# Attention with narrow diagonal key tiles packed into shared banks, and the loops over head groups written out

**Profile.** How to read it: one execution, slowest core, us unless ns; L and a number is a source line. 1 busy time by engine, 2 the same in 40 slices (tenths; PEclk the granted TensorE clock), 3 DMA queues, 4 the chain that set the end, 5 groups by cost and what they waited for, 6 DMA issues and landing times. The chain is left out here.

```text
span 325.7 us, 6702 instructions
## 1 busy us (share of the span) xinstructions
PE 275.2 (85%) x2176; PEld 154.9 (48%) x2176; DVE 128.5 (39%) x383; ACT 212.9 (65%) x320; POOL 157.4 (48%) x271
## 2 busy tenths in 40 slices
PE   4999198888878788887888986999998999999970
PEld 2454022222223232222313435765666999999960
DVE  0899300102002010200201446466435556888880
ACT  2021279898989989898998976652127566665620
POOL 5788323334242332425653230007787742777773
PEclk9999559999999999999999999999999999999996
DMA  5599958643919979400300000001149136000000
GB/s 149 197 379 342 349 172 296 198 158 84 270 46 230 70 186 121 121 8 27 104 1 2 2 1 0 2 1 50 54 49 282 47 79 195 29 31 29 19 14 0
DMA packets 37804, 35.77 MB, mean 110 GB/s; under 512 B 11172, under 2 KB 27431, under 8 KB 37778
## 3 DMA queue, kind: packets, MB, share of 16 engines
q1 hardware_dynamic: 36050, 32.38, 38.4%
q0 software_dynamic: 1728, 3.05, 2.9%
HBM read 20.03 MB, written 15.90 MB: 110 GB/s over the span
## 5 line engine op out<-in xcount | busy, mean ns | idle before, releaser
L712 ACT ACTIVATE p_sb<-ps_s 128x1024 f32<-128x1024 f32 (+1 forms) x192 | 140.6, 819 | 19.9 <-PE ps_s L649 18.5
L750 POOL TENSOR_SCALAR_AFFINE_SELECT p_sb<-p_sb 128x256 f32<-128x256 f32 x128 | 51.0, 408 | 96.8 <-ACT p_sb L712 95.5
L624 PE MATMUL ps_pv<-p_sb,v_st 128*32 128x512 f32 (+3 forms) x768 | 84.2, 511 | 6.2 <-DVE o_sb L768 3.9
L649 PE MATMUL ps_s<-qT,kT 32*128 32x512 f32 (+3 forms) x384 | 44.7, 455 | 20.5 <-ACT p_sb L712 16.0
L649 PEld LDWEIGHTS ps_s<-qT,kT 32*128 32x128 f32 x384 | 19.2, 188 | 77.6 <-ACT p_sb L712 70.4
L768 DVE COPY o_sb<-ps_pv 128x512 f32<-128x512 f32 x16 | 11.1, 692 | 68.9 <-PE ps_pv L624 68.9
L941 POOL DMA_INDIRECT expert_in<-rows,ex_slot_to x16 | 15.6, 972 | 30.0 <-DVE ex_slot_to L1345 25.4
L774 DVE RECIPROCAL inv<-ps_tr 128x16 f32<-128x16 f32 x16 | 4.1, 258 | 60.4 <-PE ps_tr L636 60.4
L624 PEld LDWEIGHTS ps_pv<-p_sb,v_st 128*32 128x32 f32 x768 | 15.4, 109 | 25.8 <-issue 9.9
L1210 ACT ACTIVATE v<-w_ug 128x1024 f32 x22 | 23.2, 1057 | 5.3 <-issue 5.3
L973 POOL DMA_INDIRECT out<-ex_normal,ex_ids_to x22 | 23.1, 1050 | 4.4 <-issue 4.4
(11 more groups left out here) (146 smaller groups left out, 362.4 us busy)
## 6 DMA issues: line engine op xcount, KB each, us to landing
qT<-q_parts SPq DMA_DIRECT2D x8, 512.0 KB, 4.3
kT<-k_parts SPq DMA_DIRECT2D x8, 512.0 KB, 6.0
q_parts<-parts SPq DMA_DIRECT2D x4, 512.0 KB, 5.3
k_parts<-parts SPq DMA_DIRECT2D x4, 512.0 KB, 6.3
w_ug<-in_L_ffn_Wu SPq DMA_DIRECT2D x1, 1792.0 KB, 8.7
w_ug<-in_L_ffn_Wg SPq DMA_DIRECT2D x1, 1792.0 KB, 10.8
expert_in<-zeros SPq DMA_DIRECT2D x1, 1408.0 KB, 16.0
sums<-zeros SPq DMA_DIRECT2D x1, 1408.0 KB, 15.6
```

The lines of the kernel that those rows point to most:

```text
L624: mm = pe.matmul(ps_pv[h * VW:(h + 1) * VW, q0:QC], m.v_st[b][:, kt, h, :], p_sb[:, j % P_SLOTS, h, q0:QC], start=j in CHUNK_START, stop=j ...
L649: mm = pe.matmul(ps_s[i % S_BUFS][:, h % 2, q0:QC], m.kT[b][rows, kt * P:(kt + 1) * P], m.qT[b][rows, c * QC + q0:(c + 1) * QC], start=Tru ...
L712: act.activation(p_sb[:, j % P_SLOTS, 2 * pair:2 * pair + 2, q0:QC], ps_s[i % S_BUFS][:, :, q0:QC], ACT.Exp, scale=SCALE)\
L750: pool.affine_select(out=block_, in_=block_, compare_op=ALU.is_ge, fill=0.0, base=0, pattern=[[0, 2], [1, P]], channel_multiplier=-1)\
```

**Old kernel.**

| | us |
|---|---|
| time, median of 3 runs | 330.07 |
| the profiled execution, its own time | 327.45 |
| its span in the profile | 325.7 |
| ScalarE busy in the span | 212.9 |
| TensorE busy in the span | 275.2 |

**Computes.**

```python
x = L0_attn_x                                   # [2, 1024, 128], float32
q, k, v = split(x @ W_qkv + b_qkv)              # 16 heads, dk = 8; q, k rotated (RoPE)
attn = einsum('bhqd,bhkd->bhqk', q, k) / sqrt(dk)
attn = softmax(attn + causal, axis=-1)          # causal: -inf above the diagonal
x = layernorm(x + (attn @ v) @ W_proj + b_proj)
x = layernorm(x + experts(x))
```

**Modification.** Each unit (a batch of a head group) has 9 groups in place of 12. Two narrow tiles on the diagonal whose widths sum to 512 columns share a group, also across the two query chunks, so that every exponential has 1024 columns, 144 in all in place of 192. A shared group is made by eight score matmuls and added by eight matmuls with the values; where its pieces belong to two chunks, the second piece is added one group later, with the first group of its own chunk. GpSimd masks each diagonal piece by an instruction of its own, so a group with two diagonal pieces has two per pair of heads. The slots of `p_sb` run on across turns, the lag of `turn_out` is 4 groups in place of 5, and the loops over the head groups are written out on TensorE, ScalarE, GpSimd and VectorE.

```diff
-KEY_ORDER = [[0, 3, 1, 2], [0, 7, 1, 6, 2, 5, 3, 4]]
-CHUNK_ORDER = (1, 0)
-KEY_GROUPS = [(b, c, kt) for b in range(B) for c in CHUNK_ORDER for kt in KEY_ORDER[c]]
...
+UNIT = [((1, 4),), ((1, 0),), ((1, 5), (1, 7)), ((1, 1),), ((1, 2),), ((1, 3),),
+        ((1, 6), (0, 2)), ((0, 0),), ((0, 1), (0, 3))]
+UNIT_ADDS = [((j, c, kt),) if len(UNIT[j]) == 1 else tuple((j, c_, kt_) for c_, kt_ in UNIT[j])
+             for j in range(len(UNIT)) for c, kt in UNIT[j][:1]]
+SHARED_ITEM = 6
+UNIT_ADDS[SHARED_ITEM] = ((SHARED_ITEM, 1, 6),)
+UNIT_ADDS[SHARED_ITEM + 1] = ((SHARED_ITEM + 1, 0, 0), (SHARED_ITEM, 0, 2))
...
+def place(c, kt):
+    at = 0
+    for c_, kt_ in next(pieces for pieces in UNIT if (c, kt) in pieces):
+        if (c_, kt_) == (c, kt):
+            break
+        at += QC - diagonal(c_, kt_)
+    return at, diagonal(c, kt), QC - diagonal(c, kt)
...
-    OUT_LAG = 5
+    OUT_LAG = 4
...
                 def add_pv(it, j):
...
-                    for h in range(GH):
-                        mm = pe.matmul(ps_pv[h * VW:(h + 1) * VW, q0:QC], m.v_st[b][:, kt, h, :],
-                                       p_sb[:, j % P_SLOTS, h, q0:QC], start=j in CHUNK_START,
-                                       stop=j in CHUNK_END)
+                    adds = UNIT_ADDS[j % UNIT_GROUPS]
+                    for n, (own_, c, kt) in enumerate(adds):
+                        at, q0, width = place(c, kt)
+                        slot = (it * GROUPS + b * UNIT_GROUPS + own_) % P_SLOTS
+                        for h in range(GH):
+                            mm = pe.matmul(ps_pv[h * VW:(h + 1) * VW, q0:QC], m.v_st[b][:, kt, h, :],
+                                           p_sb[:, slot, h, at:at + width],
+                                           start=j in CHUNK_START and n == 0,
+                                           stop=j in CHUNK_END and n == len(adds) - 1)
                     mm.then_inc(groups_done, 1)
...
                 def scores(it, j):
...
-                    for h in range(GH):
-                        i = 2 * j + h // 2
...
-                        if h % 2:
-                            mm.then_inc(scores_ready, 1)
+                    for n, (c, kt) in enumerate(UNIT[j % UNIT_GROUPS]):
+                        at, q0, width = place(c, kt)
+                        for h in range(GH):
+                            i = 2 * j + h // 2
...
+                            if h % 2 and n == len(UNIT[j % UNIT_GROUPS]) - 1:
+                                mm.then_inc(scores_ready, 1)
...
-                turn(0, None)
-                with pe.Fori(1, LAST_TURN) as it:
-                    turn(it, it - 1)
-                turn(LAST_TURN, LAST_TURN - 1, True)
+                for it in range(NG):
+                    turn(it, it - 1 if it else None, it == LAST_TURN)
...
-                            act.wait_ge(groups_done, it * GROUPS + j + 1)
+                            shared_slot = (j - P_SLOTS) % GROUPS % UNIT_GROUPS == SHARED_ITEM
+                            act.wait_ge(groups_done, it * GROUPS + j + 1 + shared_slot)
                         act.wait_ge(scores_ready, it * ITEMS + i + 1)
-                        act.activation(p_sb[:, j % P_SLOTS, 2 * pair:2 * pair + 2, q0:QC],
-                                       ps_s[i % S_BUFS][:, :, q0:QC], ACT.Exp, scale=SCALE)\
+                        act.activation(p_sb[:, (it * GROUPS + j) % P_SLOTS, 2 * pair:2 * pair + 2, :],
+                                       ps_s[i % S_BUFS][:, :, :], ACT.Exp, scale=SCALE)\
                             .then_inc(exps_done, 1)
-                with act.Fori(0, NG) as it:
+                for it in range(NG):
                     turn(it)
...
+                                for a in at:
+                                    pool.affine_select(out=heads[:, :, a:a + P], in_=heads[:, :, a:a + P],
...
+                                        .then_inc(masked, 1)
```

More of the change, by code:

```diff
@@ L64 @@
            if FINISH_LAG + k * (ROUTED - 1 - FINISH_LAG) // (ROUTED - 1) == i] for i in range(ROUTED)]
-KEY_ORDER = [[0, 3, 1, 2], [0, 7, 1, 6, 2, 5, 3, 4]]
-CHUNK_ORDER = (1, 0)
-KEY_GROUPS = [(b, c, kt) for b in range(B) for c in CHUNK_ORDER for kt in KEY_ORDER[c]]
[L73 to L76, removed]
+UNIT = [((1, 4),), ((1, 0),), ((1, 5), (1, 7)), ((1, 1),), ((1, 2),), ((1, 3),),
[5 more added lines that the diff above has]
+UNIT_ADDS[SHARED_ITEM + 1] = ((SHARED_ITEM + 1, 0, 0), (SHARED_ITEM, 0, 2))
+UNIT_GROUPS = len(UNIT)
+CHUNK_START = [b * UNIT_GROUPS + j for b in range(B) for j in (0, SHARED_ITEM + 1)]
+CHUNK_END = [b * UNIT_GROUPS + j for b in range(B) for j in (SHARED_ITEM, UNIT_GROUPS - 1)]
+OUT_CHUNK = [(b, c) for b in range(B) for c in (1, 0)]
+ITEMS = 2 * B * UNIT_GROUPS
 ROT = 4
@@ L90, in is_diagonal, with diagonals @@
     return kt >= TPC * c
-DIAGONAL_BEFORE = [2 * sum(is_diagonal(c, kt) for _, c, kt in KEY_GROUPS[:j])
-                   for j in range(len(KEY_GROUPS) + 1)]
+def place(c, kt):
[5 more added lines that the diff above has]
+    return at, diagonal(c, kt), QC - diagonal(c, kt)
+def diagonals(j):
+    return [place(c, kt)[0] for c, kt in UNIT[j % UNIT_GROUPS] if is_diagonal(c, kt)]
+DIAGONAL_BEFORE = [2 * sum(len(diagonals(i)) for i in range(j)) for j in range(B * UNIT_GROUPS + 1)]
 def count_from(start=0):
@@ L509, in attend @@
 def attend(nc, d, m, ctx):
-    GROUPS = len(KEY_GROUPS)
+    GROUPS = B * UNIT_GROUPS
     DIAGONALS = DIAGONAL_BEFORE[-1]
@@ L520, in attend @@
     LAST_TURN = NG - 1
-    OUT_LAG = 5
+    OUT_LAG = 4
     EARLY_AT = [CHUNK_END[EARLY - 1] + OUT_LAG + 1 + 2 * n for n in range(EARLY)]
-    BIAS_TURNS = [j for j, (b, c, kt) in enumerate(KEY_GROUPS) if not is_diagonal(c, kt)][:N // QC]
+    BIAS_TURNS = [j for j in range(GROUPS) if not diagonals(j)][:N // QC]
     with ExitStack() as own:
@@ L614, in add_pv @@
                 def add_pv(it, j):
-                    b, c, kt = KEY_GROUPS[j]
-                    q0 = diagonal(c, kt)
+                    b = j // UNIT_GROUPS
                     if j in CHUNK_START:
@@ L620, in add_pv @@
                     pe.wait_ge(exps_done, it * ITEMS + 2 * j + 2 + S_BUFS)
-                    if is_diagonal(c, kt):
+                    if diagonals(j):
                         pe.wait_ge(masked, it * DIAGONALS + DIAGONAL_BEFORE[j + 1])
-                    for h in range(GH):
-                        mm = pe.matmul(ps_pv[h * VW:(h + 1) * VW, q0:QC], m.v_st[b][:, kt, h, :],
-                                       p_sb[:, j % P_SLOTS, h, q0:QC], start=j in CHUNK_START,
-                                       stop=j in CHUNK_END)
+                    adds = UNIT_ADDS[j % UNIT_GROUPS]
[7 more added lines that the diff above has]
+                                           stop=j in CHUNK_END and n == len(adds) - 1)
                     mm.then_inc(groups_done, 1)
@@ L645, in scores @@
                     pe.wait_ge(exps_done, it * ITEMS + 2 * j + 2)
-                    for h in range(GH):
-                        i = 2 * j + h // 2
[L648 to L652, removed]
-                        if h % 2:
-                            mm.then_inc(scores_ready, 1)
+                    for n, (c, kt) in enumerate(UNIT[j % UNIT_GROUPS]):
+                        at, q0, width = place(c, kt)
+                        for h in range(GH):
+                            i = 2 * j + h // 2
+                            rows = slice(h * ROW_STEP, h * ROW_STEP + FEAT)
+                            mm = pe.matmul(ps_s[i % S_BUFS][:, h % 2, at:at + width],
+                                           m.kT[b][rows, kt * P:(kt + 1) * P],
+                                           m.qT[b][rows, c * QC + q0:(c + 1) * QC],
+                                           start=True, stop=True)
+                            if h % 2 and n == len(UNIT[j % UNIT_GROUPS]) - 1:
+                                mm.then_inc(scores_ready, 1)
                 def turn_att(n):
@@ L706, in turn @@
                         j, pair = i // 2, i % 2
-                        _, c, kt = KEY_GROUPS[j]
-                        q0 = diagonal(c, kt)
                         if pair == 0:
-                            act.wait_ge(groups_done, it * GROUPS + j + 1)
+                            shared_slot = (j - P_SLOTS) % GROUPS % UNIT_GROUPS == SHARED_ITEM
+                            act.wait_ge(groups_done, it * GROUPS + j + 1 + shared_slot)
                         act.wait_ge(scores_ready, it * ITEMS + i + 1)
-                        act.activation(p_sb[:, j % P_SLOTS, 2 * pair:2 * pair + 2, q0:QC],
-                                       ps_s[i % S_BUFS][:, :, q0:QC], ACT.Exp, scale=SCALE)\
+                        act.activation(p_sb[:, (it * GROUPS + j) % P_SLOTS, 2 * pair:2 * pair + 2, :],
+                                       ps_s[i % S_BUFS][:, :, :], ACT.Exp, scale=SCALE)\
                             .then_inc(exps_done, 1)
-                with act.Fori(0, NG) as it:
+                for it in range(NG):
```

(21 more changed lines are left out.)

**Effect.** New time over old: 0.9675, so faster.

The kernel takes 318.30 us (median of 4 runs, 317.6 to 320.1) in place of 329.74 us (median of the 4 runs of before beside it): the ratio is 0.9675, 95% interval 0.9616 to 0.9733, or 11.4 us. The profiled execution after the change has a span of 316.6 us, against 325.7 us before.

A forecast was written before the change was run, and what follows sets the result against it. ScalarE's exponentials were taken to set the attention stage's pace, TensorE as next limit. Eight units gain 11.6 us, the stage's end gives back about 1 us: 330.1 - 10.6, about 319.5 us, range 314.5 to 326.

The forecast's parts named there:

- The sum of a unit: Attention stage on ScalarE: a unit falls from 18.87 to 17.4 us, 8 x 1.45 = 11.6 us gained.
- the starts: ScalarE, narrow exponentials made wide: 17.15 us of exponentials per unit at 0.953 us each, 0.6 us less.
- the waits: ScalarE behind narrow tiles: three waits of 0.3 to 0.5 us, some 1.1 us per unit, lose their place.
- TensorE's work: TensorE in the steady attention stretch, the next limit: its 15.7 us of each unit stays, all matmuls kept.
- The prediction's way to a slower kernel: TensorE's small-matmul bursts and double-mask wait lose over 1.5 us more per unit, near 332 us; chance of slower 0.06.
- 0.3 us of waiting left in a unit: ScalarE waiting in each unit after the change: 0.3 us expected to remain, giving 17.4 us per unit.
- The end of the stage: End of the attention stage: gives back about 1 us, since the last group is wide and masked twice.
- The loops: Written-out loops: counted as nothing, since the sequence shows no gap where one turn follows another.

**Why the prediction held, and which of its terms did not.**

The forecast was a gain of 10.6 us, to 319.5 us. Measured are 318.3 us, a gain of 11.4 us. A unit in what follows is one batch of one head group; there are eight.

**The main cause: narrow exponentials no longer leave ScalarE waiting for scores.** With the narrow tiles packed but every shared exponential still issued in two pieces, so that there are 192 exponentials of the old shapes and loops written out, the attention stage took 142.3 us. With the same 192 exponentials and loops and the tiles in the old places it took 155.8 us. So the packing without fewer exponentials is worth 13.5 us of the stage, and dropping the 48 starts another 1.2 us (141.1 us).

The mechanism stands in the trace of the kernel before, behind a tile of 128 queries, whose exponentials have 256 columns:

```profile
117.78 0.64 PE L624 MATMUL ps_pv<-p_sb,v_st 128*32 128x256 f32 x8
...
118.52 0.51 PE L649 MATMUL ps_s<-qT,kT 32*128 32x512 f32 x4
...
119.07 1.02 ACT L712 ACTIVATE p_sb<-ps_s 128x1024 f32<-128x1024 f32 x1 [0.32 <-PE ps_s L649]
```

The scores of the next group start when the first exponential of this group has freed their buffers, here at 118.52 us, and 0.55 us later their exponential can start. In between ScalarE has only the second exponential of this group, about 0.3 us when it has 256 columns, so it waits 0.32 us. At full width the second exponential takes 0.9 us and covers the way. One row of the timeline of the kernel after the change, the scores of a shared bank:

```profile
103.82 0.51 PE L673 MATMUL ps_s<-qT,kT 32*128 32x256 f32 x8 [0.33 <-ACT p_sb L734]
```

These eight matmuls of 256 columns take 0.51 us, as four of 512 columns did, and ScalarE runs on through them without a wait.

The longest wait of a unit before, 0.48 us ahead of a tile of 256 queries, has another cause, again in the kernel before:

```profile
112.73 0.69 DVE L768 COPY o_sb<-ps_pv 128x512 f32<-128x512 f32 x1 [7.23 <-PE ps_pv L624]
...
113.65 1.06 PE L624 MATMUL ps_pv<-p_sb,v_st 128*32 128x512 f32 x8 [0.61 <-POOL p_sb L750]
...
114.64 0.39 PE L649 MATMUL ps_s<-qT,kT 32*128 32x256 f32 x4
...
115.07 3.68 ACT L712 ACTIVATE p_sb<-ps_s 128x512 f32<-128x512 f32 x6 [0.47 <-PE ps_s L649]
```

The sum at 113.65 us is the first of a chunk. In the code it waits for VectorE to copy the chunk before out of `ps_pv`, which ends at 113.42 us, and for the masks of its own tile. The profile names GpSimd, but of the three masks that it runs from 112.36 to 113.48 us this tile needs the first alone. The scores stand behind this sum in TensorE's queue. In the kernel before with the sums of the last group of each chunk cut to 32 columns, so that the copy comes earlier, this wait vanished and a unit took 18.20 us in place of 18.87 us. The two waits behind tiles of 128 queries stayed at 0.26 and 0.31 us, although the sums cut short were the ones ahead of those scores: TensorE's own work makes at most 0.07 us of each. Packing also took 1.3 us off TensorE's work in a unit, and no run parts that from the fuller tiles.

The Trainium skill, in Perfetto Trace Analysis, section Identifying Performance Opportunities, says that the same gap repeating on the engine that should be saturated can mean too little buffer space for the next tile. Here gaps of 0.3 to 0.5 us repeated in every unit, and with the same three buffers the two behind tiles of 128 queries were gone once the tiles in the buffers were full.

**The sum of a unit was right, its two terms were not.** Predicted were 18.87 to 17.4 us, of it 0.6 us from the starts and 0.8 us from the waits; measured 17.33 us. The step that failed is the price of the starts. I took 0.756 us for 768 columns and 0.344 us for 256 as what a narrow exponential costs ScalarE, and these means were formed among waits. Within an unbroken run a start costs 0.055 us: with 6 more of them a unit's run grew from 16.93 to 17.26 us, and 0.13 of the 0.33 us were taken back from the remaining wait. The starts were worth 0.33 - 0.13 = 0.20 us of a unit. The rest, 1.34 us from the kernel before (17.74 us of runs and 1.13 us of waits) to the packed one with split exponentials (17.26 and 0.27 us), comes from the waits, and only 0.86 us of it shows as waits. The other 0.48 us lay inside the runs. Of it 0.16 us are waits too short for the timeline: in these units ScalarE is busy 17.51 of 18.87 us and 17.19 of 17.53 us. The other 0.32 us are busy time of the same 24 exponentials, because one that follows a wait does not overlap with the one ahead of it; after the change an exponential lasts 1.05 us on average, and in a run one starts every 16.93/18 = 0.94 us. That the starts, priced at three times their worth, and the waits, priced too low, came to the right sum is luck.

By the Trainium skill, Perfetto Trace Analysis, section Optimizing Scalar/DVE Operations, a ScalarE instruction on PSUM has an overhead of about 51 ns of engine time, and about twice that in its profiled duration. The trace agrees on the first: 0.055 us for each start in an unbroken run.

**TensorE's work did not stay the same.** The prediction carried 15.7 us of TensorE over into each unit. It fell to 14.4 us with the same number of matmuls, and the small ones now run in one burst: eight score matmuls of 256 columns take 0.51 us, four took 0.39 us. The prediction's way to a slower kernel, bursts of eight small matmuls and sums that wait for a double mask, did not come about: over the whole stage TensorE waited 0.3 us for GpSimd. These are two of TensorE's waits after the change, in us in total, times, and the longest:

```profile
PE ps_pv L646 <- DVE o_sb L791: 6.7, 8, 0.8
...
PE ps_pv L646 <- POOL p_sb L773: 0.3, 1, 0.3
```

Predicted was 0.3 us of waiting left in a unit; 0.40 us are left, and the first row is where it comes from. Eight times in the stage a sum waits for VectorE to copy the finished chunk out, above all the first sum of a unit. The timeline after the change shows it:

```profile
112.71 0.66 PE L659 MATMUL ps_tr<-ident_f,o_sb 128*128 128x128 f32 x4
...
113.41 0.26 DVE L797 RECIPROCAL inv<-ps_tr 128x16 f32<-128x16 f32 x1 [4.09 <-PE ps_tr L659]
113.70 0.29 DVE L802 TENSOR_TENSOR att<-ps_tr,inv 128x128 f32<-128x128 f32 x1
113.91 0.68 DVE L791 COPY o_sb<-ps_pv 128x512 f32<-128x512 f32 x1
114.64 1.07 PE L646 MATMUL ps_pv<-p_sb,v_st 128*32 128x512 f32 x8 [0.83 <-DVE o_sb L791]
...
115.64 0.50 PE L673 MATMUL ps_s<-qT,kT 32*128 32x512 f32 x4
...
116.24 5.78 ACT L734 ACTIVATE p_sb<-ps_s 128x1024 f32<-128x1024 f32 x6 [0.40 <-PE ps_s L673]
```

VectorE does the rows of the chunk before first, and those were turned just then; the scores that ScalarE needs stand in TensorE's queue behind the sum. So this wait is of a kind that the kernel before had too, with 0.48 us: a chunk's first sum waits for VectorE's copy, with scores behind it. The packing removed the other kind. Another order here wasn't tried.

**The end of the stage** was mis-sized: it was predicted to give back about 1 us, for a last group that is wide and masked twice. From the end of the last exponential to the first matmul of the next stage it is 187.00 - 181.33 = 5.67 us after the change and 196.99 - 193.18 = 3.81 us before, so 1.86 us. (The profiled execution lost 2.8 us behind its last exponential; the rest came with a lower granted clock, told in the last section, and with the packed kernel of split exponentials, which kept the full clock, it was 1.8 us.) The timeline there, first before, then after the change:

```profile
193.18 1.28 ACT L719 ACT_TABLE_LOAD   x1
193.27 0.66 PE L636 MATMUL ps_tr<-ident_f,o_sb 128*128 128x128 f32 x4
193.88 0.64 PE L624 MATMUL ps_pv<-p_sb,v_st 128*32 128x256 f32 x8
...
194.58 0.69 DVE L768 COPY o_sb<-ps_pv 128x512 f32<-128x512 f32 x1
...
196.99 1.06 PE L1003 MATMUL ps_g<-ident_f,att 128*128 128x128 f32 x8 [0.95 <-PEq L554]
```

```profile
181.33 1.28 ACT L741 ACT_TABLE_LOAD   x1
...
182.41 1.07 PE L646 MATMUL ps_pv<-p_sb,v_st 128*32 128x384 f32 x16 [0.26 <-POOL p_sb L773]
...
183.41 0.66 PE L659 MATMUL ps_tr<-ident_f,o_sb 128*128 128x128 f32 x4
...
184.61 0.68 DVE L791 COPY o_sb<-ps_pv 128x512 f32<-128x512 f32 x1
...
187.00 1.26 PE L1026 MATMUL ps_g<-ident_f,att 128*128 128x128 f32 x8 [0.94 <-PEq L573]
```

The double mask and the two-piece sum were foreseen. Not foreseen was that the turn of the chunk before now stands behind the last sum and no longer ahead of it, so VectorE's last copy starts 3.28 us after the last exponential in place of 1.40 us.

**The loops** were counted as nothing, because ScalarE showed no gap where one turn follows another. The rows read for that end at 114.59 us, before the end of a turn; it lies inside the run of six exponentials from 115.07 us shown above, and no gap of 0.15 us or more is there either. But a loop's cost does not lie at the end of a turn. Written out in the kernel before, the loops cost 0.8% (ratio 1.0081, 1.0048 to 1.0115), and ScalarE's alone 0.7% (1.0071, 1.0049 to 1.0093), since from the first score to the exponential it then takes 0.54 us in place of 0.48 us, and before the change that way was exposed several times in a unit. In the packed kernel it is exposed once. With the loops of ScalarE and VectorE put back there, it fell from 0.60 to 0.54 us, but VectorE took 0.11 us more ahead of it, from its reciprocal to its multiplication; the kernel took 317.9 us (ratio to before 0.9640 against 0.9675, the intervals overlap). So for the change as a whole the count of nothing came out within what the times can show, by two small effects of opposite sign, and for the kernel before it did not.

**What to carry to other kernels.**

When one engine's instructions and the work that feeds them alternate through a few buffers, compare the shortest instruction with the way through the feeder (here 0.3 us against 0.55 us); a narrow tile costs its own start (here 0.055 us) and then a wait for what follows it (here 0.3 us), and the second is the larger. Don't price small instructions by their mean among waits: take an unbroken run, and count what the busy time of the same instructions loses when the waits go. Where the exposed way is a chain of half a microsecond, even a change of the code's form that adds 0.06 us to it shows in the time.

**What the runs showed of the hardware.**

Written-out code on ScalarE was slower than a loop in the kernel before: units of 19.0 to 19.3 us in place of 18.87 us, and 0.7% of the time, with nothing else changed. The way from the first of four score matmuls to the exponential was 0.06 us longer: 0.54 against 0.48 us at 384 columns, and in the packed kernels 0.60 against 0.54 us at 512 columns. On VectorE it was the other way round: from the reciprocal to the multiplication that waits for it 0.29 us written out (113.41 to 113.70 us after the change) and 0.40 us in the loop (112.22 to 112.62 us with the loops put back). What makes either wasn't tried.

In the profiled execution after the change TensorE's clock was granted at 0.72 from 186 to 190 us, where the attention gives way to the next stage, so part of these 4 us was spent at the lower of its two levels, 1.2 GHz; in the 4 us ahead TensorE had been busy for 2.38 us (the first figure behind the comma; the clock is the third from the end):

```profile
182.00:186.00 4.00, 2.38 (x28) 1.33 (x24) 1.15 (x3) 0.81 (x2) 0.26 (x1) 1.00 0.00 0
186.00:190.00 4.00, 3.01 (x17) 2.58 (x17) 1.14 (x6) 2.63 (x8) 0.00 (x0) 0.72 0.02 4
```

The packed kernel with split exponentials has the same end and was granted 1.00 there after 2.29 of 4.00 us; from the last exponential to the end of the span it took 134.3 us, where the kernel after the change took 135.3 us in its profiled execution. With the loops of ScalarE and VectorE put back, 0.67 was granted from 185 to 189 us after 2.40 of 4.00 us, and that part took 136.0 us. What decides it stays open.
